# Spreading routing weights over the partitions: 54 TensorE products against transfers of a DRAM row

## The chip, the cores and the metric

One Trainium2 chip, all 8 cores. The kernel is one program, and each core runs it on its own 8 of 64 graphs with all of the weights. Nothing is exchanged between cores. The metric is the device time of one execution, in microseconds, of the slowest core.

## The reference, cut to what matters

`x` is (64 graphs, 128 nodes, 128 features). Four layers follow each other, each with a graph part and a mixture of experts, both with a residual on a layer norm of `x`:

```
x = x + L0_gnn(ln(x))   # attention masked by adj     x = x + L0_ffn(ln(x))   #  8 experts, hidden 512, relu
x = x + L1_gnn(ln(x))   # 2 convolutions, 4 LSTMs     x = x + L1_ffn(ln(x))   #  8 experts, hidden 128, gelu
x = x + L2_gnn(ln(x))   # attention over 256 edges    x = x + L2_ffn(ln(x))   # 16 experts, hidden 256, relu
x = x + L3_gnn(ln(x))   # hops split by adj           x = x + L3_ffn(ln(x))   #  8 experts, hidden 256, gelu
```

Every mixture picks two experts per token but is written densely:

```
top 2 of (token @ gate + bias)  ->  weights w[token, expert], zero for all others
out = sum over e of  w[:, e] * (act(token @ W1[e] + b1[e]) @ W2[e] + b2[e])
```

The change concerns the factor `w[:, e]`, which has one value per token and is needed by every hidden unit.

## The kernel before, in words

A core has 8 graphs in 2 groups ("sides") of 4, that is 512 tokens a side. Activations lie transposed: 128 features on the partitions, 512 tokens along the free dimension. Every wide TensorE product has 512 columns. To keep single precision with the faster fp32r type, an operand is split into a high part and a low rest, and a product is taken as three: high x high, low x high, high x low (L917 to L919 for the first matrix, L1069 to L1071 for the second).

A mixture runs over units k, each 128 hidden values of an expert: 4 units per expert in layer 0, 1 in layer 1, 2 in layers 2 and 3, so 32, 8, 32 and 16 units a side. For a unit: Up (three products into one of two PSUM banks of the side), Hid (L972, ScalarE: activation, PSUM to a work buffer in SBUF), Scale (L990, VectorE: times the weights of the expert, in SBUF in place), High (L1006, ScalarE: high half), Low (L1023, VectorE or GpSimd, half of the units each: the rest), Down (three products that accumulate in the side's fourth bank). Five buffers (NS) and two banks (UPS) let units overlap.

Scale needs the expert's weights of 512 tokens on all 128 partitions. They are the row e of `own_weights`, a transposed table with experts on the partitions. Spread (L946) makes them with one product: a selector column for e, broadcast to 128, times `own_weights`, gives the row on every partition of PSUM bank 2. There is one such product per expert and side, (8 + 8 + 16 + 8) x 2 = 80, and it waits until the last unit of the expert before is multiplied, because there is one bank.

Routing (11 ticks) makes the tokens' halves, the gates' logits, the two best, their weights, and at tick 8 a transposition of the table; at tick 9 ScalarE copies it to `own_weights` (L735) and at tick 10 VectorE forms a low half (L762). Tail adds the mixture's result to x.

The weights of experts come by DMA into three regions: `big` (layers 0 and 2), `mid` (LSTM, layer 3), `small` (layer 1). Split casts them to a high and a low part (L460, L469). The sync engine (SP) issues all transfers, from one list written by hand: x, constants, the experts of layer 0, the LSTM, the experts of layer 1 at once; then the experts of layer 2 when layer 0's last Down is done, those of layer 3 when the LSTM is done, then the output.

On every engine the instructions run in the order in which they were issued. One planner, `merged`, sets it for all: each row of stages offers its next tick, a tick has a cost per engine (COSTS, costs) and ticks that it needs, and the planner takes the one with the lowest rank, which is the planned start plus YIELD of that stage. DELAY puts off the first tick of a row, GAP spaces the ticks of parts, HOP is the assumed time between dependent ticks. Waits on semaphores are separate from this: a bad plan costs time, not correctness.

Of the kernel before, what the change touches and what calls it, by code (L numbers as in the profile page):

```python
# [21 lines left out]
P = 128  # L22
# [140 lines left out]
class Side:  # L163


    def __init__(self, chip, tag):
# [23 lines left out]
        self.state = [self.sb(f"state_{half}", [P, COLS // 2], F32R) for half in ("high", "low")]  # L190
        self.stats = self.sb("stats", [P, GB, 6])
# [27 lines left out]
class Stage:  # L219
# [26 lines left out]
    def pool(self, pool, t):  # L246
        pass
# [176 lines left out]
class Split(Stage):  # L424
# [4 lines left out]
    def __init__(self, weights, columns, scales=((0, COLS, 1.0),), pooled=lambda c: c % 2, tables=None):  # L429
# [4 lines left out]
        self.pooled = [bool(pooled(c)) for c in range(self.n)]  # L434
        self.loads_before = weights.loads
# [4 lines left out]
    chained = False  # L440

# [36 lines left out]
    def pool(self, pool, t):  # L478
        if t and self.pooled[t - 1]:
            self.low_half(pool, t - 1).then_inc(self.w.low_ready[1], 1)  # L480

# [189 lines left out]
class Routing(Stage):  # L671
# [7 lines left out]
    def __init__(self, side, norm, layer):  # L679
# [4 lines left out]
        self.weights_high = side.sem("weights_high_ready")  # L684
        self.top_step, self.exp_ready = side.sem("top_step"), side.sem("exp_ready")
# [36 lines left out]
    def act(self, act, t):  # L722
# [100 lines left out]
class Mixture:  # L823
# [5 lines left out]
    def __init__(self, chip, routing, split, former):  # L829
# [8 lines left out]
        self.experts = count_of(side, "mix_experts", layer.E)  # L838
# [14 lines left out]
        self.parts = [self.down, self.low, self.high, self.scale, self.hid, self.spread, self.up]  # L853
# [17 lines left out]
    def second(self, k):  # L871
        return slice((2 * k + 1) * P, (2 * k + 2) * P)

# [18 lines left out]
class Up(Part):  # L892
# [5 lines left out]
    def needs(self, k):  # L898
# [4 lines left out]
        if k >= mix.UPS:  # L903
            before.append((mix.hid, k - mix.UPS))
        return before

    def pe(self, pe, k):
# [6 lines left out]
        if k >= mix.UPS:  # L914
            pe.wait_ge(mix.hid_ready, mix.units + k - mix.UPS + 1)
# [6 lines left out]
class Spread(Part):  # L922


    def __init__(self, mixture):
        super().__init__(mixture)
        self.ticks = mixture.layer.E
# [21 lines left out]

class Hid(Part):  # L950
# [5 lines left out]
    def needs(self, k):  # L956
        mix = self.mix
        before = [(mix.up, k)]
        if k >= mix.NS:
# [6 lines left out]
    def act(self, act, k):  # L966
        mix = self.mix
        act.wait_ge(mix.up_ready, mix.units + k + 1)
        if k >= mix.NS:
# [6 lines left out]
class Scale(Part):  # L976
# [5 lines left out]
    def needs(self, k):  # L982
        mix = self.mix
        return [(mix.hid, k), (mix.spread, k // mix.layer.HT)]

    def dve(self, dve, k):
        mix = self.mix
        dve.wait_ge(mix.hid_ready, mix.units + k + 1)
        dve.wait_ge(mix.spread_ready, mix.experts + k // mix.layer.HT + 1)
# [958 lines left out]
def ticks_of(*stages):  # L1948
# [5 lines left out]
HOP = 0.4  # L1954
# [3 lines left out]
YIELD = {"biases.OutputBiases": 1.09, "chain00.Attention": -0.129, "chain00.Norm": -1.105,  # L1958
# [269 lines left out]
```

## Time and profile before

| | |
|---|---|
| median of 3 runs | 513.24 us (512.97 to 515.61) |
| time of the profiled execution | 513.02 us |
| its span, slowest core (2) | 511.3 us |
| spans of all cores | 505.7 to 511.3 us |
| mean granted TensorE clock, core 2 | 0.930 |
| HBM traffic of a core | 15.65 MB read, 0.52 MB written |

The span runs from the first to the last instruction of a core. An engine's busy time counts the stretches in which it has an instruction in work; TensorE's ends are modelled, and a product's duration is longer than the distance at which products follow each other. Granted clock 1.00 is TensorE's higher level (2.4 GHz), 0.5 the lower (1.2 GHz). "What ended the idle time" names the instruction that a waiting one was released by.

### The profile page before, as it was taken

The page shows a single profiled execution, that of the slowest core. Times are in us where ns is not written, and L with a number is a line of the kernel's source. Part 1 is how long each engine was busy: PE and PEld are TensorE (multiplying, and loading weights), DVE is VectorE, ACT ScalarE, POOL GpSimd, SP SyncE. Part 2 cuts the span into 40 slices and gives each one's busy share as a digit, 9 for nine tenths or more (in the row PEclk, how much of TensorE's full clock was granted, in tenths as well). Part 3 has the DMA queues.
Part 4 walks back from the last instruction along what each step waited for, and adds up shares of the span by engine and source line. Part 5 has one row for each costly group of instructions (what it writes and reads, how often), then busy time and mean ns, then how long its engine had stood idle before and what let it go on. Part 6 is the DMA issues. An engine that isn't in the chain of part 4 may idle for free.

```text
span 511.3 us, 8660 instructions; the slowest of 8 cores (505.7 to 511.3 us)
## 1 busy us (share of the span) xinstructions
PE 442.0 (86%) x2041; PEld 347.5 (68%) x2041; DVE 350.9 (69%) x881; ACT 350.0 (68%) x693; POOL 189.3 (37%) x188
## 2 busy tenths in 40 slices
PE   2748899999998787884889877999999999999996
PEld 2536686767876667773656755787888788667775
DVE  1786998987874456666576542677867857786774
ACT  2546899787894576653576824669787869866974
POOL 2553535264553001202124512056445545245243
PEclk9956999999998999885599996899999999999899
DMA  8950000000004600000400000000000000000001
GB/s 215 329 189 3 0 2 1 1 1 1 0 2 124 206 1 1 2 0 1 167 0 2 0 2 0 2 0 3 1 0 2 1 2 3 0 1 1 2 0 42
DMA packets 2929, 16.72 MB, mean 33 GB/s; under 512 B 321, under 2 KB 449, under 8 KB 1218
## 3 DMA queue, kind: packets, MB, share of 16 engines
q1 hardware_dynamic: 2882, 16.18, 9.8%
q8 instruction: 19, 0.31, 0.3%
q14 instruction: 28, 0.23, 0.2%
HBM read 15.65 MB, written 0.52 MB: 32 GB/s over the span
## 4 chain that ended last, share of the span: by engine, by line
PE 64%; DVE 12%; ACT 10%; issue 9%; POOL 2%; DMA 1%; DVEq 0%; POOLq 0%; ACTq 0%; SPq 0%
PE group_psum L917 7%; PE group_psum L919 7%; PE group_psum L918 7%; PE group_psum L1069 6%; PE group_psum L1070 6%; PE group_psum L1071 6%; PE group_psum L946 4%; PE group_psum L556 2%; PE group_psum L1306 2%; DVE group_work L990 2%; PE group_psum L1326 2%; DVE group_hid_low L1023 1%; ACT group_hid_high L1006 1%; ACT big_high L460 1%; PE group_psum L712 1%
## 5 line engine op out<-in xcount | busy, mean ns | idle before, releaser
L1023 POOL TENSOR_TENSOR group_hid_low<-group_work,group_hid_high 128x512 fp32r<-128x512 f32 x88 | 121.7, 1385 | 151.9 <-ACT group_hid_high L1006 151.8
L972 ACT ACTIVATE group_work<-group_psum,constants 128x512 f32<-128x512 f32 x176 | 117.7, 684 | 27.9 <-PE group_psum L1071 14.2
L990 DVE TENSOR_TENSOR group_work<-group_work,group_psum 128x512 f32<-128x512 f32 x176 | 116.0, 683 | 29.9 <-PE group_psum L946 16.4
L1006 ACT ACTIVATE group_hid_high<-group_work 128x512 fp32r<-128x512 f32 x176 | 106.0, 626 | 26.8 <-DVE group_work L990 25.6
L1023 DVE TENSOR_TENSOR group_hid_low<-group_work,group_hid_high 128x512 fp32r<-128x512 f32 x88 | 66.6, 758 | 21.0 <-ACT group_hid_high L1006 19.9
L917 PE MATMUL group_psum<-tokens_high,big_high 128*128 128x512 f32 x128 | 55.0, 429 | 1.2 <-ACT group_work L972 1.1
L1069 PE MATMUL group_psum<-group_hid_high,big_high 128*128 128x512 f32 x128 | 52.6, 411 | 3.5 <-DVE group_hid_low L1023 1.8
L918 PE MATMUL group_psum<-tokens_low,big_high 128*128 128x512 f32 x128 | 51.9, 405 | 0.0
L919 PE MATMUL group_psum<-tokens_high,big_low 128*128 128x512 f32 x128 | 51.8, 405 | 0.0
L1070 PE MATMUL group_psum<-group_hid_low,big_high 128*128 128x512 f32 x128 | 50.5, 394 | 0.0
L1071 PE MATMUL group_psum<-group_hid_high,big_low 128*128 128x512 f32 x128 | 50.3, 393 | 0.0
L469 POOL TENSOR_TENSOR big_low<-big_raw,big_high 128x512 fp32r<-128x512 f32 x16 | 22.3, 1402 | 65.3 <-ACT big_high L460 65.3
L946 PE MATMUL group_psum<-group_own_weights,selector 128*128 128x512 f32 x80 | 33.4, 420 | 4.3 <-DVE group_work L990 2.2
L523 ACT ACTIVATE group_work<-x_all,group_shift,group_rstd 128x128 f32<-128x128 f32 x64 | 26.3, 482 | 14.1 <-POOL group_shift L539 14.1
L1069 PEld LDWEIGHTS group_psum<-group_hid_high,big_high 128*128 128x128 f32 x128 | 24.1, 188 | 13.1 <-issue 8.2
L917 PEld LDWEIGHTS group_psum<-tokens_high,big_high 128*128 128x128 f32 x128 | 24.9, 195 | 9.1 <-issue 3.9
L919 PEld LDWEIGHTS group_psum<-tokens_high,big_low 128*128 128x128 f32 x128 | 24.9, 194 | 6.2
L918 PEld LDWEIGHTS group_psum<-tokens_low,big_high 128*128 128x128 f32 x128 | 25.0, 195 | 5.1 <-issue 0.2
L1071 PEld LDWEIGHTS group_psum<-group_hid_high,big_low 128*128 128x128 f32 x128 | 24.1, 188 | 5.6
L1070 PEld LDWEIGHTS group_psum<-group_hid_low,big_high 128*128 128x128 f32 x128 | 24.1, 188 | 5.1 <-issue 0.5
L556 PE MATMUL group_psum<-constants,group_work 128*128 128x128 f32 x72 | 17.7, 350 | 9.9 <-DVE group_work L1475 6.4
L946 PEld LDWEIGHTS group_psum<-group_own_weights,selector 128*128 128x128 f32 x80 | 15.0, 188 | 14.2 <-issue 11.4
(282 smaller groups left out, 884.7 us busy)
## 6 DMA issues: line engine op xcount, KB each, us to landing
big_raw<-in_experts SPq DMA_DIRECT2D x8, 1024.0 KB, 13.7
mid_raw<-in_lstm SPq DMA_DIRECT2D x2, 1024.0 KB, 22.5
mid_raw<-in_experts SPq DMA_DIRECT2D x2, 1024.0 KB, 7.9
small_raw<-in_experts SPq DMA_DIRECT2D x1, 1024.0 KB, 26.2
constants<-in_constants SPq DMA_DIRECT2D x1, 972.5 KB, 7.7
x_all<-in_x SPq DMA_DIRECT2D x2, 256.0 KB, 5.8
out<-x_all SPq DMA_DIRECT2D x2, 256.0 KB, 2.1
constants<-in_constants SPq DMA_DIRECT2D x1, 359.0 KB, 5.8
```

Source lines behind the costliest of these rows:

```text
L556: mm = pe.transpose(tile_of(fill.psum, b), tile_of(source, b), chip.const("ident"))
L917: pe.matmul(bank, w.high[:, mix.first(k)], high_x, start=True, stop=False)
L918: pe.matmul(bank, w.high[:, mix.first(k)], low_x, start=False, stop=False)
L919: pe.matmul(bank, w.low[:, mix.first(k)], high_x, start=False, stop=True).then_inc(mix.up_ready, 1)
L946: pe.matmul(mix.side.spread[:, :], chip.selector[:, e:e + 1].to_broadcast([P, P]), chip.own_weights[mix.g][:, :], start=True, stop=True).t ...
L972: act.activation(mix.hidden(k), mix.side.up[k % mix.UPS][:, :], mix.layer.act, bias=self.chip.const(f"b1_{mix.layer.n}")[:, k:k + 1]).then ...
L990: dve.tensor_tensor(mix.hidden(k), mix.hidden(k), mix.side.spread[:, :], ALU.mult).then_inc(mix.scaled_ready, 1)
L1006: act.activation(mix.halves(k)[0], mix.hidden(k), ACT.Copy).then_inc(mix.high_ready, 1)
L1023: return engine.tensor_tensor(low, mix.hidden(k), high.bitcast(F32), ALU.subtract)
L1069: pe.matmul(bank, w.high[:, mix.second(k)], high, start=False, stop=False)
L1070: pe.matmul(bank, w.high[:, mix.second(k)], low, start=False, stop=False)
L1071: pe.matmul(bank, w.low[:, mix.second(k)], high, start=False, stop=(k == mix.K - 1)).then_inc(mix.down_ready, 1)
```

## The change

1. `spread_by_pe` experts of a mixture are still spread by a product: 1 in layer 0, all 8 in layer 1, 2 in layers 2 and 3. That leaves (1 + 8 + 2 + 2) x 2 = 26 products and removes 54 (the few words of the change say 52).
2. For the other experts a new part, Rows, works on SP. Routing copies the table's rows for the experts to `work[5]` on ScalarE (all layers). Tick 0 stores them to a DRAM tensor. Each later tick reads one row of it with a step of 0 over 128 partitions into one of 4 ring buffers of the side (each 128 x 512, 256 KB), once the multiplication of the expert four before is done.
3. The rings lie in `small_raw` (side 0) and `small_high` (side 1). So the load of layer 1's experts now waits for the last Scale of layer 0, and the first row of layers 2 and 3 waits for the last Down of layer 1, on both sides.
4. For these experts Hid writes its result into its own PSUM bank; Scale reads it there, multiplies by the ring's row and writes the work buffer. The wait for a free work buffer moves from Hid to Scale, and Up waits for Scale, not Hid, to have its bank free.
5. The bulk loads become ticks of a stage (Load) that the planner orders on SP with the rows. The planner has a fifth resource, D, for transfers. HOP, YIELD, DELAY and GAP have new values throughout (about 90, 20 and 5 numbers, left out below).

```diff
+            act.activation(self.side.work[5][0:E, :], self.turned_weights.psum[0:E, :], ACT.Copy).then_inc(self.rows_ready, 1)
...
             dve.wait_ge(self.weights_high, self.n + 1)
+            dve.wait_ge(self.rows_ready, self.n + 1)
...
-        self.experts = count_of(side, "mix_experts", layer.E)
+        self.spread_by_pe = layer.E if layer.n == 1 else 1 if layer.HT == 4 else 2
+        self.experts = count_of(side, "mix_experts", self.spread_by_pe)
...
+    def by_dma(self, k):
+        return k // self.layer.HT >= self.spread_by_pe
+
+    def raw_hidden(self, k):
+        return self.side.up[k % self.UPS][:, :] if self.by_dma(k) else self.hidden(k)
...
-            pe.wait_ge(mix.hid_ready, mix.units + k - mix.UPS + 1)
+            pe.wait_ge(mix.scaled_ready if mix.by_dma(k - mix.UPS) else mix.hid_ready, mix.units + k - mix.UPS + 1)
...
+class Rows(Part):
+    RING = 4
+    def costs(self, t):
+        return [("D", 1.2)]
...
+    def sp(self, sp, t):
+        mix = self.mix
+        if t == 0:
+            sp.wait_ge(mix.routing.rows_ready, mix.routing.n + 1)
+            sp.dma_start(self.held, mix.side.work[5][0:mix.layer.E, :]).then_inc(self.stored, 16)
+            return
+        e = mix.spread_by_pe + t - 1
+        if t == 1:
+            sp.wait_ge(self.stored, 16 * (self.stores + 1))
+            for user in mix.small_before:
+                sp.wait_ge(user.down_ready, user.units + user.K)
+        if self.freed[e]:
+            former, k = self.freed[e]
+            sp.wait_ge(former.scaled_ready, former.units + k + 1)
+        sp.dma_start(self.ring[self.slots[e][0]], self.held[e:e + 1, :].to_broadcast([P, COLS]))\
+            .then_inc(self.filled[self.slots[e][0]], 16)
...
-        act.activation(mix.hidden(k), mix.side.up[k % mix.UPS][:, :], mix.layer.act,
+        act.activation(mix.raw_hidden(k), mix.side.up[k % mix.UPS][:, :], mix.layer.act,
...
+        if mix.by_dma(k):
+            slot, filled = mix.rows.slots[k // mix.layer.HT]
+            dve.wait_ge(mix.rows.filled[slot], filled)
+            if k >= mix.NS:
+                dve.wait_ge(mix.down_ready, mix.units + k - mix.NS + 1)
+            dve.tensor_tensor(mix.hidden(k), mix.raw_hidden(k), mix.rows.ring[slot], ALU.mult)\
+                .then_inc(mix.scaled_ready, 1)
+            return
...
-                load(small, ins["experts1"], splits[1])
-
-                for mixture in (first, second):
-                    sp.wait_ge(mixture.down_ready, mixture.units + mixture.K)
-                load(big, ins["experts2"], splits[2])
-
-                for lstm in lstms:
-                    sp.wait_ge(*lstm.done)
-                load(mid, ins["experts3"], splits[3])
+                for stage, t in order:
+                    stage.sp(sp, t)
```

## Rows read from the trace of the kernel before

**Rows 1.** The page's part 1: busy us, share of the span, instructions.
```profile
PE 442.0 (86%) x2041; PEld 347.5 (68%) x2041; DVE 350.9 (69%) x881; ACT 350.0 (68%) x693; POOL 189.3 (37%) x188
```
**Rows 2.** Windows: length, busy us per engine, granted clock, DMA share, GB/s.
```profile
16.00:32.00 16.00, 11.16 (x41) 8.93 (x41) 12.87 (x24) 10.16 (x24) 9.91 (x8) 0.84 0.99 330
32.00:48.00 16.00, 10.02 (x33) 7.49 (x33) 12.97 (x64) 6.07 (x15) 4.91 (x6) 0.52 0.04 17
42.00:160.00 118.00, 112.26 (x486) 85.64 (x485) 96.89 (x210) 95.75 (x185) 57.26 (x51) 0.98 0.00 1
160.00:320.00 160.00, 124.33 (x639) 100.87 (x640) 89.42 (x269) 91.63 (x209) 31.70 (x38) 0.86 0.12 40
320.00:448.00 128.00, 126.66 (x600) 101.68 (x599) 95.80 (x235) 99.81 (x180) 57.23 (x49) 0.98 0.00 1
448.00:511.00 63.00, 57.79 (x249) 43.22 (x247) 42.46 (x100) 44.05 (x78) 25.75 (x24) 0.97 0.03 9
```
**Rows 3.** TensorE's waits: total us, times, longest; 42 to 160, then 320 to 511.
```profile
PE group_psum L1069 <- DVE group_hid_low L1023: 1.6, 3, 0.7
PE group_psum L917 <- ACT group_work L972: 1.1, 4, 0.3
...
PE group_psum L946 <- DVE group_own_weights L762: 1.2, 2, 0.8
```
**Rows 4.** Groups by line: busy us, mean ns of one, idle before and its enders.
```profile
L946 PE MATMUL group_psum<-group_own_weights,selector 128*128 128x512 f32 x80 | 33.4, 420 | 4.3 <-DVE group_work L990 2.2 <-DVE group_own_weights L762 1.8
...
L972 ACT ACTIVATE group_work<-group_psum,constants 128x512 f32<-128x512 f32 x176 | 117.7, 684 | 27.9 <-PE group_psum L1071 14.2 <-PE group_psum L919 12.3
L1006 ACT ACTIVATE group_hid_high<-group_work 128x512 fp32r<-128x512 f32 x176 | 106.0, 626 | 26.8 <-DVE group_work L990 25.6 <-issue 0.4
L460 ACT ACTIVATE small_high<-small_raw 128x512 fp32r<-128x512 f32 x4 | 2.5, 620 | 0.0
L735 ACT ACTIVATE group_own_weights<-group_psum 128x512 fp32r<-128x512 f32 x8 | 4.7, 588 | 0.0
L1412 ACT ACTIVATE group_psum<-group_psum 128x512 f32<-128x512 f32 x2 | 1.1, 562 | 0.0
...
L990 DVE TENSOR_TENSOR group_work<-group_work,group_psum 128x512 f32<-128x512 f32 x176 | 116.0, 683 | 29.9 <-PE group_psum L946 16.4 <-ACT group_work L972 11.8 <-issue 0.2
```
**Rows 5.** Timeline of TensorE: start, us, instruction.
```profile
381.03 0.40 PE L1071 MATMUL group_psum<-group_hid_high,big_low 128*128 128x512 f32 x1
381.26 0.62 PE L946 MATMUL group_psum<-group_own_weights,selector 128*128 128x512 f32 x2
381.72 0.40 PE L1069 MATMUL group_psum<-group_hid_high,big_high 128*128 128x512 f32 x1
```
**Rows 6.** Window of L946 alone: length, TensorE busy (count), granted clock, DMA share, GB/s.
```profile
320.00:440.00 120.00, 12.79 (x32) 0.98 0.01 1
```
**Rows 7.** VectorE's largest group by line from 440 to 511.
```profile
L990 DVE TENSOR_TENSOR group_work<-group_work,group_psum 128x512 f32<-128x512 f32 x34 | 22.1, 681 | 5.8 <-PE group_psum L946 5.4 <-ACT group_work L972 0.3
```
**Rows 8.** Transfers: KB each, us to landing; then their issue on SP, ns min/median/max.
```profile
small_raw<-in_experts SPq DMA_DIRECT2D x1, 1024.0 KB, 26.2
x_all<-in_x SPq DMA_DIRECT2D x2, 256.0 KB, 5.8
out<-x_all SPq DMA_DIRECT2D x2, 256.0 KB, 2.1
...
L2098 SPq DMA_DIRECT2D big_raw<-in_experts x8: 328/550/1983, 3.7 to 159.6; - x8
```
**Rows 9.** By line: ns min/median/max, first and last start; layer 1's products, layer 2's first multiplications.
```profile
L1069 PE MATMUL group_psum<-group_hid_high,small_high x16: 388/432/476, 262.9 to 298.2; 128*128 128x512 f32 x16
L990 DVE TENSOR_TENSOR group_work<-group_work,group_psum x6: 679/682/687, 330.7 to 335.8; 128x512 f32<-128x512 f32 x6
```
**Rows 10.** Timeline of TensorE, first and last of seven starts.
```profile
474.41 0.77 PE L917 MATMUL group_psum<-tokens_high,mid_high 128*128 128x512 f32 x1
...
477.12 0.57 PE L1069 MATMUL group_psum<-group_hid_high,mid_high 128*128 128x512 f32 x1
```

More of the change, by code:

```diff
@@ L246, in pool @@
     def pool(self, pool, t):
+        pass
+    def sp(self, sp, t):
         pass
@@ L434, in __init__ @@
         self.pooled = [bool(pooled(c)) for c in range(self.n)]
+        self.load = None
         self.loads_before = weights.loads
@@ L440, with needs @@
     chained = False
+    def needs(self, t):
+        return [(self.load, t * self.w.pieces // self.n)] if self.load and t < self.n else []
     def costs(self, t):
@@ L903, in needs @@
         if k >= mix.UPS:
-            before.append((mix.hid, k - mix.UPS))
+            before.append((mix.scale if mix.by_dma(k - mix.UPS) else mix.hid, k - mix.UPS))
         return before
@@ L926, in __init__ @@
         super().__init__(mixture)
-        self.ticks = mixture.layer.E
+        self.ticks = mixture.spread_by_pe
     def costs(self, e):
@@ L947, in pe, with __init__, tick, costs @@
                   chip.own_weights[mix.g][:, :], start=True, stop=True).then_inc(mix.spread_ready, 1)
+class Rows(Part):
+    RING = 4
+    def __init__(self, mixture):
+        super().__init__(mixture)
+        mix, side = mixture, mixture.side
+        layer = mix.layer
+        dma = range(mix.spread_by_pe, layer.E)
+        self.ticks = 1 + len(dma) if dma else 0
+        self.ring = side.rows_ring
+        self.filled = [side.sem(f"rows_filled{slot}") for slot in range(self.RING)]
+        self.stored = side.sem("rows_stored")
+        self.slots, self.freed = {}, {}
+        if dma:
+            self.held = self.chip.nc.dram_tensor(f"{side.tag}rows{layer.n}", (layer.E, COLS), F32, kind="Internal").ap()
+            self.stores = count_of(side, "row_stores", 1)
+            first = count_of(side, "rows_spread", len(dma))
+            for n, e in enumerate(dma, first):
+                self.slots[e] = n % self.RING, 16 * (n // self.RING + 1)
+                self.freed[e] = side.slot_freed.get(n % self.RING)
+                side.slot_freed[n % self.RING] = mix, (e + 1) * layer.HT - 1
+    def tick(self, e):
+        return e - self.mix.spread_by_pe + 1
+    def costs(self, t):
+        return [("D", 1.2)]
+    def needs(self, t):
+        mix = self.mix
+        if t == 0:
+            return [(mix.routing, 9)]
+        before = [(self, 0)]
+        freed = self.freed[mix.spread_by_pe + t - 1]
+        if freed:
+            before.append((freed[0].scale, freed[1]))
+        if t == 1:
+            before += [(user.down, user.K - 1) for user in mix.small_before]
+        return before
+    def sp(self, sp, t):
+        mix = self.mix
+        if t == 0:
+            sp.wait_ge(mix.routing.rows_ready, mix.routing.n + 1)
+            sp.dma_start(self.held, mix.side.work[5][0:mix.layer.E, :]).then_inc(self.stored, 16)
+            return
+        e = mix.spread_by_pe + t - 1
+        if t == 1:
+            sp.wait_ge(self.stored, 16 * (self.stores + 1))
[6 more added lines that the diff above has]
+            .then_inc(self.filled[self.slots[e][0]], 16)
@@ L958, in needs @@
         before = [(mix.up, k)]
-        if k >= mix.NS:
+        if k >= mix.NS and not mix.by_dma(k):
             before.append((mix.down, k - mix.NS))
@@ L983, in needs @@
         mix = self.mix
+        if mix.by_dma(k):
+            full = [(mix.down, k - mix.NS)] if k >= mix.NS else []
+            return [(mix.hid, k), (mix.rows, mix.rows.tick(k // mix.layer.HT))] + full
         return [(mix.hid, k), (mix.spread, k // mix.layer.HT)]
@@ L2003, in merged @@
     order, ended = [], {}
-    free = {engine: 0.0 for engine in "PAVG"}
+    free = {engine: 0.0 for engine in "PAVGD"}
     rows = list(rows)
@@ L2044, in program @@
         small = Weights(chip, "small", 2 * LAYERS[1].K * P, 1)
+        for side, region in zip(chip.sides, (small.raw[:, :], small.high[:, :].bitcast(F32))):
+            side.rows_ring = [region[:, n * COLS:(n + 1) * COLS] for n in range(Rows.RING)]
         layer_one = LayerOneTables(chip)
```

44 lines of the change are left out of this document (34 added, 10 removed), and 51 rows, old and new, of tables (DELAY, YIELD).

## The prediction

> **What bounds the kernel now.** I read the page's busy shares first. TensorE is busy for 442 of 511 us, VectorE and ScalarE for 351 and 350, GpSimd for 189 [rows 1]. A share is only a mean over stages, so I went on to the windows, where the reader is to see two kinds of stretch [rows 2]. In the stretches that mix experts TensorE is busy for 112.3 of 118 us (42 to 160), 126.7 of 128 (320 to 448) and 57.8 of 63 (448 to 511), while ScalarE has 99.8 and VectorE 95.8 of the 128. Between 160 and 320 (the LSTM, the edges, layer 1) it has 124.3 of 160, ScalarE 91.6 and VectorE 89.4, and no engine is full: that is a chain of short dependent steps. Then the waits of TensorE: from 320 to 511 the largest entry is 1.2 us, from 42 to 160 it is 1.6 us [rows 3]. So mixing is bound by TensorE's own queue, and work taken from that queue there is worth its slot.
>
> **What a slot is.** The groups give 420 ns for a spreading product (L946) [rows 4]. That is its length in the pipeline, not its price. In the timeline the products start at 381.03, 381.26 (a row of two spreading ones) and 381.72: 0.23 us, then 0.46 us for the two [rows 5]. The price is thus 0.23 us at the full clock. Read by its duration the saving would be 54 x 0.42 = 22.7 us, which is an error of almost a factor two; I go by starts.
>
> **What is removed.** By the diff layer 0 keeps 1 expert of 8 on TensorE, layers 2 and 3 keep 2 (of 16 and 8), layer 1 all 8. For two groups of graphs that leaves 2 + 4 + 4 + 16 = 26 of 80, so 54 go (14 in layer 0, 28 in layer 2, 12 in layer 3; the title's 52 is two short of what the code does). The window from 320 to 440 holds all 32 of layer 2 [rows 6]; those of layers 0 and 3 lie in 42 to 160 and from 440, so all of them in full stretches. Layer 1's 16 stay. 54 x 0.23 = 12.4 us. The idle time ahead of L946 that ends in L990 is 2.2 us in all [rows 4], mostly of layer 1, where every unit has such a product; I take 0.5 us for the removed ones (bounds 0 and 2.2). In the last layer the multiplication waits 5.4 us, 7 times, for a spreading product [rows 7], and ScalarE then waits for it; that wait goes, but TensorE has other products meanwhile, so I count nothing more (bounds 0 and 5.4).
>
> **What is added on ScalarE and VectorE.** Each of 8 routings gets one more copy PSUM to SBUF (8 or 16 rows of 512), for which the nearest row is L735, 588 ns [rows 4]. The half of the weights on VectorE (L762) now waits for that copy too, and the first spreading product of each mixture waits for L762. The planner's costs for routing are unchanged, so its order leaves no room for the copy. Queued behind the waiting product on TensorE are other products, and it already waited for L762 four times, 1.8 us [rows 4]. Bounds: 0 where the product comes late enough, 8 x 0.6 = 4.8 us if every one is due; I take the four that already waited, 4 x 0.6 = 2.4 us. The multiplication (L990, 683 ns) has the same shape and again one operand in PSUM and one in SBUF; the activation (L972, 684 ns) now writes PSUM, and a row with 512 columns from PSUM to PSUM has 562 ns against the 588 of L735 [rows 4]. Neither engine is full, so I count 0 (bounds 0 and -1).
>
> **What is added on the queues.** A side of a layer stores its weight rows to DRAM once and then fetches 7, 14 or 6 rows, each a 256 KB write into SBUF: 54 fetches, 13.8 MB, and 6 stores. The nearest rows are the stores of x, 256 KB in 2.1 us, and its loads, 5.8 us beside the loads of the start; the sync engine issues one in 0.33 to 0.55 us (once 1.98) [rows 8]. Four ring slots per side let a fetch start three experts ahead. With both sides mixing a unit comes every 2 x 6 x 0.23 = 2.8 us per side, so a layer of 2 units per expert has 3 x 2 x 2.8 = 17 us for a fetch of at most 5.8 us plus issue, layer 0 has 33 us. The DMA engines have a share of 0.00 in both long mixing stretches [rows 2]. The first fetch of a side waits for the store: 2 x (0.55 + 2.1) = 5.3 us, at worst 2 x (0.55 + 5.8) = 12.7, behind 4 units on the old way, which last 5.6 us if the side is alone and 11 us if not. Taken: 0; bounds 0 and 6 x (12.7 - 5.6) = 43 us, which is far, and near 0 by the store of x.
>
> **Where those transfers spread.** The load of the start runs at 330 GB/s, a share of 0.99 on 16 DMA engines [rows 2], so 20.6 GB/s for each; a fetch that stayed on one engine would take 256 KB / 20.6 = 12.7 us, still under the 17 us for a refill of one side but not for two sides (54 x 12.7 = 686 us of queue). That is a rival below. The Trainium skill, DMA: Bandwidth & Descriptors, "Why a DMA increments its semaphore by 16 and not by 1", says that the slowest dimension of each access pattern that is not 1 picks the number of engines, up to sixteen. Here it is the 128 partitions, so by that rule the rival does not occur.
>
> **What is moved.** Layer 1's experts (1 MB) were loaded at the start in 26 us [rows 8], last in the queue and in nobody's way. Now they wait for the last multiplication of layer 0 (before 160 us, where the load of layer 2's experts is triggered [rows 8]) because their buffers are the rings. Their casts (4 on ScalarE, 2.5 us [rows 4], and 2 each on VectorE and GpSimd) leave a full stretch and enter the one from 160, where ScalarE is idle for 68 of 160 us [rows 2]. Their user's first Down is at 262.9, its first Up about 15 us earlier [rows 9]: some 80 us of cover, cost 0; without the cover, at least those 2.5 us. The bulk loads of layers 2 and 3 keep their triggers but stand in one queue with the fetches; the queue is free of fetches between the layers. In the other direction, layer 2's fetches wait for the last products of layer 1 on both sides, at 298.2; the first multiplication of layer 2 is at 330.7 [rows 9], and 4 units go first on the old way. 32 us of cover.
>
> **A bank held longer.** Up's products for unit k+2 now wait for the multiplication of unit k, not for its activation. One cycle of a bank is 0.69 (three products) + 0.68 + 0.68 = 2.1 us, plus one foreign operation in each of two queues (0.63 and 0.69) 3.4 us. Two banks allow 5.6 us when both sides mix, and 2.8 when one mixes alone. So it costs 0 with both, up to (3.4 - 2.8) / 2 = 0.3 us a unit alone. Most units run beside the other side's work, so I take 0; the bound is 136 units x 0.3 = 41 us.
>
> **The new order.** HOP, YIELD, DELAY and GAP change throughout, and I can't read an instruction stream from them. TensorE's free time between 160 and 320 is 160 - 124.3 = 35.7 us [rows 2]; that an order can give or take a sixth of it, 6 us, is an estimate. Taken: 0.
>
> **Sum.** The profiled execution has a span of 511.3 us and a time of 513.02, 0.2 below the median of 513.24 (both in the table of the profile before), so one stands for the other. 513.0 - 12.4 - 0.5 + 2.4 = 502.5, so I say 502.
>
> **The clock.** The granted clock is 0.98 where TensorE is full (42 to 160, 320 to 448), 0.52 in 32 to 48 where it is busy for 10.0 of 16 us [rows 2]; at the lower level a product starts every 0.43 us: 474.41 to 477.12 holds six such steps [rows 10]. If one gap like that came in each of the three mixed layers, at 7 products x 0.2 us, the sum would rise by 4.2 us; since TensorE stays full, I take 0. The Trainium skill, TensorE: Matmul & The Clock Gate, "What's actually happening", says that the throttled state is the default and activity lifts it. By that rule a change that thins TensorE's work may cost clock; by the rows the queue closes up instead of thinning, and the sum stands.
>
> **Rivals.**
> - The slots come free but are not used: the first row of a mixture is late or the copy in the routing is due everywhere (4.8 instead of 2.4), and later waits eat half of the rest. 513.0 - 6 + 2.4 = 509. For it: ScalarE is busy for 78% of 320 to 448, in one queue for both sides. Against: it is idle for the other 28 us.
> - The order also closes gaps between 160 and 320: 502.5 - 6 = 496. For it: 36 us lie there. Against: they are a chain.
> - The held bank. Where one side mixes alone every unit costs 0.3 us more. It eats the 10.5 us of gain from 35 such units on; with 60 of the 136 the time is 502.5 + 18 = 520. For it: the last units of a layer have no partner. Against: the order can put other products in a stall's place; L917's waits for the activation are 1.1 us in 42 to 160 [rows 3].
> - A fetch does not run on sixteen engines, or its trigger stands behind a wait of the other side (the queue is in order, both sides in one): each of 54 would have to be exposed by 0.2 us to cost all; at 0.5 us each 502.5 + 27 = 529.
>
> **Chances.** Forecast (498 to 506) 0.50; slots unused 0.16; order gains 0.20; held bank 0.10; late fetches 0.04. A measurement of this kernel can tell 0.5%, 2.6 us: faster is below 510.7. Faster: 0.50 + 0.20 + a third of 0.16, rounded up, = 0.76; same 0.11; slower 0.13. Range 493 to 511: it holds the forecast, nearly all of the gain by order and most of the unused slots, and leaves out the two slow cases and the ends.
>
> **What would show it.** L946 x26 and, in the mixing stretches, TensorE still full with 54 products fewer; the span of layers 2 and 3 shorter by about 9 us, layer 0 by 3. L917 waiting for the multiplication (L990's successor) for more than 5 us would show the held bank; VectorE waiting for a DMA would show late fetches; a fetch is to land in 2 to 3 us. A granted clock under 0.98 in the mixing windows, or a longer 160 to 320, would make the number wrong by another road.

## The result

The kernel after takes 506.9 us (median of 5), the kernel before 513.0 us in the same comparison: ratio 0.9876, 95% interval 0.9855 to 0.9898, so 6.1 us or 1.2% faster. One execution of 535 us, with the four cores of one die at a clock of 0.81, is not part of that ratio.

The page of the kernel after, its parts 1 and 4 (the chain that ended last) and a line of the fetches in part 6 (one side's 27; the other side's 27 have the same 3.8 us); they answer to [rows 1] and [rows 8]:

```profile
PE 433.8 (86%) x1987; PEld 337.3 (67%) x1987; DVE 359.3 (71%) x881; ACT 356.1 (70%) x701; POOL 190.0 (38%) x188
PE 57%; DVE 14%; ACT 13%; issue 11%; POOL 4%; DMA 1%; DVEq 1%; ACTq 0%; SPq 0%; POOLq 0%
small_raw<-group_rows SPq DMA_DIRECT2D x27, 256.0 KB, 3.8
```

TensorE has 2041 - 1987 = 54 instructions fewer and is busy for 8.2 us less, and the span fell by 5.9 (511.3 to 505.4). 54 slots of 0.23 us are 12.4 us, so about half of what was taken away did not come out of the span. Only 2.3 us of it are idle time by this page (505.4 - 433.8 against 511.3 - 442.0); the rest lies within the busy time, which counts a product to its end and so also holds the short gaps between starts and the products at the lower clock. The second line has PE at 57%, with VectorE and ScalarE at 27% together; before, they had 64 and 22:

```profile
PE 64%; DVE 12%; ACT 10%; issue 9%; POOL 2%; DMA 1%; DVEq 0%; POOLq 0%; ACTq 0%; SPq 0%
```

The windows of the kernel after (columns as in [rows 2]):

```profile
42.00:160.00 118.00, 108.30 (x479) 81.53 (x477) 97.02 (x205) 97.43 (x191) 51.91 (x47) 0.96 0.14 32
160.00:320.00 160.00, 134.08 (x679) 108.45 (x678) 96.89 (x297) 101.41 (x222) 39.91 (x44) 0.87 0.15 48
320.00:420.00 100.00, 98.54 (x443) 76.57 (x444) 80.31 (x159) 81.38 (x142) 46.74 (x40) 1.00 0.27 74
420.00:450.00 30.00, 21.57 (x101) 15.85 (x100) 19.73 (x67) 15.82 (x34) 14.38 (x15) 0.77 0.00 1
450.00:505.00 55.00, 48.41 (x212) 36.94 (x211) 40.84 (x82) 43.35 (x76) 22.96 (x19) 0.99 0.23 68
```

Two things are to be seen against [rows 2]. From 160 to 320 TensorE is busy for 134.1 us, not 124.3: the new order puts more mixing beside the LSTM. And there is a new hole: from 420 to 450 it has 21.6 of 30 us, at a granted clock of 0.77; before, 320 to 448 was full but for 1.3 us.

The layers start and end at other places. This table has, as a mean over the eight cores of the profiled execution, the start of the first or last product of each layer's second matrix (L1071 before, L1186 after), read from the line's view for each core; the last two columns are experiments told below (54 products left out of the kernel before; 54 put back into the kernel after):

```
                       before   after    e1_no_products   h2_products_back
layer 0, last           157.6   175.7        156.6             176.8
layer 1, first          260.2   234.0        259.4             235.2
layer 2, first          332.2   320.2        331.4             321.5
layer 2, last           442.4   419.2        437.4             425.3
layer 3, first          446.0   451.5        441.1             456.9
layer 3, last           504.1   497.9        497.0             505.1
```

Up to the first product of layer 2 the kernel after gains 12.0 us; from there to the end it takes 177.7 us where the kernel before took 171.9, with 40 products fewer in that part. Mixing layer 2 takes 99.0 us and not 110.2, but then 32.3 us pass before layer 3's second products start, not 3.6.

### The profile page after: what moved, and what is told of

It is laid out like the page before. It is cut to its first block, busy times and chain, and to the rows that moved or that the text cites. A ratio compares the mean times of both kernels' runs of the same rounds, so it can differ in the third digit from the quotient of the medians.

```text
span 505.4 us, 8642 instructions; the slowest of 8 cores (501.1 to 505.4 us)
## 1 busy us (share of the span) xinstructions
PE 433.8 (86%) x1987; PEld 337.3 (67%) x1987; DVE 359.3 (71%) x881; ACT 356.1 (70%) x701; POOL 190.0 (38%) x188
## 4 chain that ended last, share of the span: by engine, by line
PE 57%; DVE 14%; ACT 13%; issue 11%; POOL 4%; DMA 1%; DVEq 1%; ACTq 0%; SPq 0%; POOLq 0%
PE group_psum L961 6%; PE group_psum L1184 6%; PE group_psum L962 5%; PE group_psum L963 5%; PE group_psum L1185 5%; PE group_psum L1186 5%; ACT group_hid_high L1121 3%; DVE group_work L1101 3%; PE group_psum L1421 2%; ACT group_psum L1076 2%; ACT group_work L556 2%; PE group_psum L1441 2%; PE group_psum L589 2%; PE group_psum L746 2%; PE group_psum L1427 1%
## 5 line engine op out<-in xcount | busy, mean ns | idle before, releaser
L1076 ACT ACTIVATE group_psum<-group_psum,constants 128x512 f32<-128x512 f32 x136 | 88.2, 657 | 16.2 <-PE group_psum L963 14.7
L1138 DVE TENSOR_TENSOR group_hid_low<-group_work,group_hid_high 128x512 fp32r<-128x512 f32 x88 | 72.6, 830 | 14.2 <-ACT group_hid_high L1121 13.4
L961 PE MATMUL group_psum<-tokens_high,big_high 128*128 128x512 f32 x128 | 56.4, 440 | 4.6 <-DVE group_work L1101 4.0
L1101 DVE TENSOR_TENSOR group_work<-group_psum,small_high 128x512 f32<-128x512 f32 x68 | 45.9, 687 | 14.6 <-ACT group_psum L1076 12.3
L1101 DVE TENSOR_TENSOR group_work<-group_psum,small_raw 128x512 f32<-128x512 f32 x68 | 45.5, 684 | 11.4 <-ACT group_psum L1076 9.8
L1186 PE MATMUL group_psum<-group_hid_high,big_low 128*128 128x512 f32 x128 | 50.4, 393 | 0.0
L556 ACT ACTIVATE group_work<-x_all,group_shift,group_rstd 128x128 f32<-128x128 f32 x64 | 26.3, 483 | 12.9 <-POOL group_shift L572 12.8
L477 POOL TENSOR_TENSOR big_low<-big_raw,big_high 128x512 fp32r<-128x512 f32 x16 | 21.0, 1317 | 35.4 <-ACT big_high L468 35.4
L1184 PEld LDWEIGHTS group_psum<-group_hid_high,big_high 128*128 128x128 f32 x128 | 24.0, 188 | 12.7 <-issue 8.1
L1105 DVE TENSOR_TENSOR group_work<-group_work,group_psum 128x512 f32<-128x512 f32 x40 | 26.3, 681 | 8.5 <-PE group_psum L990 8.1
L1076 ACT ACTIVATE group_work<-group_psum,constants 128x512 f32<-128x512 f32 x40 | 26.4, 679 | 6.2 <-PE group_psum L963 5.9
L1186 PEld LDWEIGHTS group_psum<-group_hid_high,big_low 128*128 128x128 f32 x128 | 24.0, 188 | 5.7
```

What stands on the lines that cost most here:

```text
L556: act.activation(tile_of(side.xn, b), chip.graph(self.g, b), ACT.Identity, bias=side.shift[:, b:b + 1], scale=side.rstd[:, b:b + 1]).then_ ...
L961: pe.matmul(bank, w.high[:, mix.first(k)], high_x, start=True, stop=False)
L1076: act.activation(mix.raw_hidden(k), mix.side.up[k % mix.UPS][:, :], mix.layer.act, bias=self.chip.const(f"b1_{mix.layer.n}")[:, k:k + 1]). ...
L1101: dve.tensor_tensor(mix.hidden(k), mix.raw_hidden(k), mix.rows.ring[slot], ALU.mult)\
L1138: return engine.tensor_tensor(low, mix.hidden(k), high.bitcast(F32), ALU.subtract)
L1184: pe.matmul(bank, w.high[:, mix.second(k)], high, start=False, stop=False)
```

## The experiments

**The products alone, and the copy alone.** Both keep the order of the kernel before.

```diff
 e1_no_products (before.py, Spread.pe; the multiplication uses the last row made: wrong weights)
+        if e >= mix.made:        # made = 1, 8, 2, 2 experts
+            return
 e2_copy (before.py, Routing.act and .dve)
+            act.activation(self.side.work[5][0:E, :], self.turned_weights.psum[0:E, :], ACT.Copy).then_inc(self.rows_ready, 1)
+            dve.wait_ge(self.rows_ready, self.n + 1)
```

> The kernel before in its own order, with the 54 spreading products left out and nothing put in their place: the multiplications of these experts use the last row that was spread (the weights are wrong, no operation but the products goes). Theory A (a product is worth its slot of 0.23 us in TensorE's queue, and the order then decides what is kept): 54 x 0.23 = 12.4 us less, plus up to 2 us of waits, so 498 to 501 us. Theory B (TensorE's slots turn into idle time, because ScalarE and VectorE set the pace, so removal alone brings only what was measured, about 6 us): 505 to 508 us. By the duration in the groups (0.42 us each) it would be 490 us.

> The kernel before in its own order, with only the routing's extra copy on ScalarE (8 or 16 rows of 512) and VectorE's wait for it, 8 times. The prediction took 2.4 us (bounds 0 and 4.8): 515.4 us. Theory A: 1 to 3 us more. If the copy explains what was missing from the gain it would have to be 5 us or more.

Measured: e1_no_products 507.1 us against 512.4 (ratio 0.9891, 0.9852 to 0.9930), 5.3 to 5.6 us less: the time of Theory B, not of A (whether by B's reason is tested next). Taking 54 products from a queue that was full, with nothing added and nothing moved, brings 0.10 us a product, not 0.23. e2_copy: 513.8 against 512.4 (1.0019, 0.9993 to 1.0045): some 1 us, not to be told from nothing.

The slowest core of e1_no_products has this part 1:

```profile
PE 429.2 (85%) x1987; PEld 334.6 (66%) x1987; DVE 351.1 (70%) x881; ACT 348.1 (69%) x693; POOL 189.6 (38%) x188
```

TensorE is busy for 442.0 - 429.2 = 12.8 us less, as much as the slots say, but its span is only 6.6 us shorter (504.7): it is idle for 6.2 us more. The table says where. In e1_no_products layer 0 ends 1.0 us earlier (14 x 0.23 = 3.2 were removed), layer 2's mixing is 4.2 us shorter (28 x 0.23 = 6.4), and from layer 2's last to layer 3's last product 2.1 us (12 x 0.23 = 2.8). In layer 2 the granted clock is 1.00 on all cores with the products and without them (333 to 442 us before, 332 to 437 in e1_no_products), so there the clock does not take back what is missing. TensorE's waits in e1_no_products from 42 to 505 us show on whom it now waits within mixing (its L1072, L918 and L975 are L1069, L917 and L972 of before):

```profile
PE group_psum L1072 <- DVE group_hid_low L1026: 4.1, 5, 1.4
PE group_psum L918 <- ACT group_work L975: 3.0, 8, 0.8
PE group_psum L1072 <- POOL group_hid_low L1026: 2.5, 6, 0.7
```

Three lines of the kernel before, 42 to 511 us:

```profile
PE group_psum L917 <- ACT group_work L972: 2.2, 6, 0.8
PE group_psum L1069 <- DVE group_hid_low L1023: 2.0, 5, 0.7
...
PE group_psum L1069 <- POOL group_hid_low L1023: 1.8, 5, 0.6
```

The waits of the second product for VectorE's low half have doubled, and all three together have grown by 3.6 us. Of the 4.1 us, 3.6 lie in 42 to 160 us, that is in layer 0, whose products brought the least (before, [rows 3]: 1.6 us). This is one core of one execution each, and the view does not see waits that hide within busy time. How full an engine is does not say where the waits come: VectorE is fullest from 80 to 96 us (15.75 of 16 us before), and no wait for its low half falls there in either kernel.

**The other engines made lighter.** Is it their pace that keeps the slots? From the sixth unit of each mixture on, f0_before_light lets activation, multiplication, high and low half work on 256 of 512 columns (so most hidden values are not computed anew), with all 80 products; f3_both_light does so in e1_no_products. The other two shorten one operation in e1_no_products.

```diff
+        n = COLS // 2 if k >= mix.NS else COLS       # COLS // 4 in f1 and f2
-        dve.tensor_tensor(mix.hidden(k), mix.hidden(k), mix.side.spread[:, :], ALU.mult)
+        dve.tensor_tensor(mix.hidden(k)[:, 0:n], mix.hidden(k)[:, 0:n], mix.side.spread[:, 0:n], ALU.mult)
...  (f0, f3: Hid, High and Low likewise; f1: High alone; f2: this one alone)
```

> The kernel before in its own order with all 80 products. From the sixth unit of every mixture on, the activation, the multiplication, the high and the low half work on 256 of 512 columns (the other half of each buffer keeps older values); TensorE does all it did. Theory C (what the removal of 54 products freed was soaked up by waits on the steps of ScalarE, VectorE and GpSimd between the first and the second product of a unit): TensorE is not alone the bound even in the kernel before, so this gains some us: 503 to 510. Theory D (TensorE alone is the bound of mixing): within 2 us of the kernel before.

> As the light kernel before, and the 54 spreading products left out too. Theory C: with the other engines' steps short a removed product is worth its slot: 10 to 13 us less than the light kernel before. Theory D' (a removed product is never worth more than about 0.1 us, for instance because the clock takes back what it gives): 5 to 7 us less than it, as it was without the lightening.

> 54 products left out as before (507 us), and only ScalarE's high half is shorter: 128 of 512 columns from the sixth unit on, some 0.3 us less for each of 136 units. Theory C with ScalarE as the pace: 501 to 504 us. With VectorE as the pace, or none of them: 505 to 507.

> 54 products left out (507 us), and only VectorE's multiplication is shorter: 128 of 512 columns from the sixth unit on, some 0.4 us less each. Theory C with VectorE as the pace: 500 to 504 us; else 505 to 507. Equal gains here and for the high half would say that it is the length of the chain through both and not one queue.

Measured, against 512.7 us: f0 510.3 (0.9947, 0.9914 to 0.9981), f3 501.4 (0.9776, 0.9722 to 0.9831), f2 505.1 (0.9844, 0.9778 to 0.9910), f1 512.0 (0.9994, 0.9964 to 1.0024). With the other engines light 54 products are worth 510.3 - 501.4 = 8.9 us, with the true load 5.6. The 8.9 lies between what Theory C (10 to 13) and Theory D' (5 to 7) gave, and the intervals of these two prices overlap. Two finer measures part them. The spans as a mean over the eight cores and over all executions behind the ratios, good to less than 1 us, fall by 6.4 us with the true load (509.1 to 502.7) and by 9.6 with the light one (505.9 to 496.4). And layer 2's mixing, which is the same on all eight cores to some 0.2 us, falls by 4.2 us with the true load and by 6.0 with the light one (109.6 to 103.6), nearly the full 6.4, at a granted clock of 1.00 in all four kernels. So the load of ScalarE, VectorE and GpSimd holds back a part, some 3 us over the kernel. The other 3 us of the 12.4 are not accounted for; f3's clock is a little lower than f0's (one minus the clock, times the span, is 38.4 us against 36.9), which goes with 1.5 of them.

The same halving, with all products in place, brings only 2.4 us, just outside of what either theory gave (503 to 510 us, or within 2 us) and with an interval of 1 to 4, so f0 does not part C from D by itself. Layer 2's mixing is 0.6 us shorter by it: there TensorE was nearly alone the bound of the kernel before, but with little in reserve behind it. Over the whole kernel the clock blurs this price, as the same product of one minus the clock and the span rises from 34.7 to 36.9 us.

One engine alone does not explain it: f2 gains 2 us on e1_no_products with overlapping intervals, and f1, which should have gained or done nothing, is 5 us slower than it. That is not the accident of one core: the mean over the cores and executions is 4.9 us longer as well. It goes with a lower granted clock (0.926 against 0.932 in the mean, 3.3 of the 4.9 us by the product above), and layer 2's mixing is 1.3 us longer at a clock of 1.00. Over the kernel the low half on VectorE, an operation that was not touched, takes 840 ns in the mean where it took 768 (more on it in the last section). So in a fixed order a shorter operation can cost time; which of the two comes first, no run shows.

**Numbers and structure exchanged.** The whole of HOP, YIELD, DELAY and GAP is swapped between the two kernels.

```diff
 e3_old_numbers: after.py                e4_new_numbers: before.py
-HOP = 0.43 ... (numbers of after)       -HOP = 0.4 ... (numbers of before)
+HOP = 0.4  ... (numbers of before)      +HOP = 0.43 ... (numbers of after)
```

> The kernel after with the planner's numbers (HOP, YIELD, DELAY, GAP) of before; rows and loads have none and so go as early as their needs allow. Everything of the change but the new order. Theory A: the old numbers were fitted to other costs, so they can lose a few us anywhere; if the structure itself is sound and the order of after only has a hole between layers 2 and 3, this is 500 to 508 us with no idle stretch of TensorE over 3 us around 420 to 450. Theory B (transfers or held banks cost the missing 5 us in any order): 506 to 515 us with waits of L961 for L1101 well above the 4.6 us of after.

> The kernel before with the planner's numbers of after (no rows, no loads among the stages): the new order alone. Theory A: the new numbers carry the hole between layers 2 and 3 with them and fit the 80 products badly: 515 to 525 us. If the new numbers are by themselves better than the old it is under 511 us, and the gain of the change is partly theirs.

Measured: e3 564.9 us (1.1000, 1.0951 to 1.1048), e4 598.8 us (1.1666, 1.1616 to 1.1716), both far outside of what either theory gave. The numbers fit one structure only. The swaps can't tell what the new order is worth, and "a few us anywhere" was too small by a factor of ten. In e3 TensorE waits for the multiplication more than twice as long as in after (4.6 us, below):

```profile
PE group_psum L961 <- DVE group_work L1101: 10.8, 13, 3.7
```

The longest of these waits is a late row, a case of the last rival: VectorE waits for it, and TensorE for VectorE. It is the only one in e3; the other 7.1 us end in the multiplication for other reasons.

```profile
56.92 0.69 DVE L1101 TENSOR_TENSOR group_work<-group_psum,small_raw 128x512 f32<-128x512 f32 x1 [3.12 <-DMA small_raw<-group_rows]
57.76 0.77 PE L961 MATMUL group_psum<-tokens_high,big_high 128*128 128x512 f32 x1 [3.67 <-DVE group_work L1101]
```

**The products put back into the kernel after, and the fetches taken out.** These keep its order.

```diff
 h2_products_back (after.py, Down.pe, behind mix.wait_low; the result is not used)
+        if mix.by_dma(k) and k % mix.layer.HT == 0:
+            e = k // mix.layer.HT
+            pe.matmul(mix.side.spread[:, :], chip.selector[:, e:e + 1].to_broadcast([P, P]),
+                      chip.own_weights[mix.g][:, :], start=True, stop=True)
 e7_few_fetches (after.py, Rows.sp; Scale waits for the first filling only: wrong weights)
+        if t > self.RING:
+            return
```

> The kernel after with 54 spreading products put back on TensorE, each ahead of the second products of its expert's first unit, where it waits for nothing more; their result is used by nobody, the transfers stay. It prices a product's slot in the new order. At 0.23 us each 506.9 + 12.4 = 519 us. As their removal from the old order brought 5.6 us (0.10 each), the same here gives 512 to 513 us; then removed products and new order do not add up to more than the measured 6 us, and the new order brings nothing by itself. If it is under 509 us, the new order carries the gain and the products hardly any.

> The kernel after with only the first four fetches of a row per mixture and side: 24 instead of 54, later experts are multiplied by the rows of earlier ones and wait for no new ones. If the transfers cost anything (late rows, or a slower VectorE: its low half takes 830 ns on average against 758 before), it is 2 us or more faster than the 506.9 us of after. Theory (the transfers are covered): 505.5 to 507.5 us.

Measured: h2 514.9 us against 513.5 (1.0020, 0.9998 to 1.0041); e7 505.8 us (0.9859, 0.9831 to 0.9886). Against the 506.9 us of after, 54 products cost 8.0 us in the new order (7.4 by the difference of the ratios, 8.1 in the mean over cores and executions), 0.15 each, between the two values expected. And with them in place all else in the change (new order, copy, 54 fetches, activations in PSUM) brings nothing: 1.0 to 1.4 us slower, with an interval that touches no change. So the gain of the change is the products, priced at 0.15 instead of 0.23 us. The fetches cost little: e7 without 30 of them is 1.1 us faster, within both intervals, and 0.3 us in the mean over cores and executions. The other 24 were not taken out.

The waits of TensorE in the kernel after, whole span, with the columns of [rows 3]; the two entries left out after the first belong to the setup of the edges (8.8 us, once) and to routing (4.9 us):

```profile
PE group_psum L589 <- ACT group_work L556: 13.8, 4, 6.2
...
PE group_psum L961 <- DVE group_work L1101: 4.6, 8, 1.2
PE group_psum L990 <- DVE group_work L1105: 4.3, 7, 1.1
PE group_psum L1184 <- DVE group_hid_low L1138: 3.5, 5, 1.5
```

The first has the hole. The view of the chain that ended last has these pieces between 422 and 435 us (start, us, what; the small ones are left out):

```profile
422.87 1.59 POOL mid_low L477
...
424.56 2.15 POOL mid_low L477 x2
...
427.45 0.65 POOL group_var_eps L1252
...
428.25 1.01 POOL group_rstd L1255
429.26 0.89 POOL mid_low L477
...
430.45 0.21 POOL group_var_eps L565
...
430.79 1.02 POOL group_rstd L568
...
432.30 0.50 ACT group_work L556
...
432.94 1.62 PE group_psum L589 x4
```

and TensorE, then VectorE and GpSimd beside it, from the timelines:

```profile
423.86 2.84 PE L2015 MATMUL group_psum<-constants,group_work 128*128 128x128 f32 x24
432.94 1.60 PE L589 MATMUL group_psum<-constants,group_work 128*128 128x128 f32 x4 [6.23 <-ACT group_work L556]
...
438.25 0.63 PE L962 MATMUL group_psum<-tokens_low,mid_high 128*128 128x512 f32 x1
438.67 0.63 PE L963 MATMUL group_psum<-tokens_high,mid_low 128*128 128x512 f32 x1
...
426.58 1.46 DVE L477 TENSOR_TENSOR mid_low<-mid_raw,mid_high 128x512 fp32r<-128x512 f32 x1
427.96 0.67 DVE L2034 TENSOR_TENSOR x_all<-x_all,group_psum 128x512 f32<-128x512 f32 x1
...
429.71 0.38 DVE L545 BATCH_NORM_AGGREGATE group_means<-group_stats 128x2 f32<-128x6 f32 x4
...
429.23 1.26 POOL L477 TENSOR_TENSOR mid_low<-mid_raw,mid_high 128x512 fp32r<-128x512 f32 x1
430.45 0.20 POOL L565 TENSOR_TENSOR group_var_eps<-group_means,norm_eps 128x4 f32<-128x4 f32 x1
```

TensorE idles for 6.2 us in one piece, and the products that follow start every 0.42 us, at the lower clock. What it waits for is the step from one side's graph part of layer 3 (its last products are L2015) to that side's mixing: residual (L2034), norm (L545, L565, L556), routing. The other side has nothing to mix either, since its mixing of layer 2 has just ended, at 422 us. In the kernel before, the first side's graph part comes far ahead of the other side's last products of layer 2 (444.6 us on that core), and those fill the same step. These are the graph part's products from 390 to 425 us, before and then after:

```profile
L1893 PE MATMUL group_psum<-hop_parts,group_work x8: 483/484/486, 410.7 to 413.7; 128*128 128x384 f32 x8
L2008 PE MATMUL group_psum<-hop_parts,group_work x8: 485/486/486, 419.1 to 423.1; 128*128 128x384 f32 x8
```

The casts of layer 3's weights (L477) explain less of the hole than the chain suggests, since it puts an instruction that follows directly upon another down to that one, whatever its input needed. L2034's input is done at 423.86 + 2.84 = 426.70, and it starts 1.3 us later, behind a cast on VectorE; L565's is done at 430.09, and it starts 0.4 us later, behind a cast on GpSimd. By these starts the casts hold up 1.7 of the 6.2 us, an estimate. What it would bring to cast these chunks elsewhere, or to put the graph part of layer 3 earlier, was not tried.

**Other orders.** Both are the complete kernel after with other values of the numbers, found by a random search on an estimate from the planner's costs.

```diff
-HOP = 0.43 ... (numbers of after)
+HOP = 0.441 ... (k1_order; nearly all of the 110 YIELDs and 28 DELAYs differ; k4_order likewise)
```

> The kernel after, complete, with other numbers for the planner only (found by a random search on an estimate of the order's length from the planner's costs, 15 us shorter by it than the order of after; the estimate missed the orders measured so far by 5 us or so against each other). If the order decides (the new one leaves the hole between layers 2 and 3), some of it comes true: 492 to 503 us. If the order of after is near what this structure can do: 504 to 512 us.

> As the other one, from another start of the search: by the same estimate 11 us shorter than the order of after. If such estimates carry over: 496 to 505 us; if not, 505 to 515 us.

Measured: k1 518.6 us (1.0116, 1.0081 to 1.0151), k4 517.4 us (1.0076, 1.0045 to 1.0106). Both are slower than before, so the estimate does not carry over in steps this small: it promised 15 us for k1 and 11 for k4 and was wrong by 27 and 22. Neither beats the kernel after. In k1 the waits for a norm's output are longer still, and the first and last product of layer 2 (327.4 and 428.3 in the mean) are both later than in after (320.2 and 419.2):

```profile
PE group_psum L589 <- ACT group_work L556: 16.5, 6, 5.2
...
PE group_psum L961 <- DVE group_work L1101: 6.1, 6, 2.3
```

## Why the prediction was right or wrong

The direction was right and 506.9 us lies in the range of 493 to 511, but the forecast of 502 promised a gain nearly twice the 6.1 us measured. The time lies 1 us above the forecast's own range (498 to 506), between it and the rival of the unused slots (509). Of that rival's mechanism one half came true, that later waits eat into the slots; the other, late rows and a copy that is due everywhere, did not.

- **What bounds the kernel.** TensorE's queue, as said: halving the column work of the other engines from the sixth unit on brings 2.4 us. But "work taken from that queue there is worth its slot" is the step that failed. The argument read only who is full, not how far behind the next one is. [rows 3] has few waits because the queue is full of other work; once work is removed the same steps on VectorE, ScalarE and GpSimd come up as waits. With their load halved 3 us more come out; what holds the last 3 to 4 of the 12.4 us stays open. The sign that the prediction named, TensorE still full with 54 products fewer, did not appear: it is idle for 6.2 us more in e1_no_products.
- **What a slot is.** The pitch of 0.23 us in [rows 5], and not the 420 ns of [rows 4], was the right upper bound: nothing measured came above it. The term 12.4 + 0.5 us measured 5.6 us in the old order, 8.0 in the new one, 8.9 with light neighbours (6.4, 8.1 and 9.6 in the mean over cores and executions).
- **The copy.** 2.4 us were taken; measured 1.0 with an interval that holds 0. Mis-sized, in the other direction.
- **The transfers.** Taken 0; 30 of the 54 measured 1.1 us, not to be told from 0. They land in 3.8 us and not in 2 to 3, still far under the 17 us of cover, and in the kernel after VectorE never waits for a fetched row in the listed waits. The one-engine rival (12.7 us) did not occur: the median is 3.8 us, the longest 6.2. The Trainium skill, DMA: Bandwidth & Descriptors, "Why a DMA increments its semaphore by 16 and not by 1", has sixteen engines for a pattern whose slowest dimension is 128; the 3.8 us agree.
- **What is moved.** Layer 1's load was issued at 172.8 us and took 6.0 us, its casts ran from 185.5 to 194.0, its first Up started at 212.2: covered, with 18 us and not 80, since the new order starts layer 1 some 35 us earlier.
- **The held bank.** Up waits 4.6 us, 8 times, for the multiplication, just under the 5 us named as the sign; it is on the list and not the cause. Its share was not isolated: no run has the new order with the activation in SBUF.
- **The order.** Taken 0, and the sum of order, copy, transfers and bank is 1.0 to 1.4 us slower, not to be told from 0 by the interval (1.6 us in the mean over cores and executions). But it is made of two large parts: 10.7 us gained up to the first product of layer 2, and 11.7 us lost from there on (h2_products_back against before, which have the same products: 321.5 to 505.1 is 183.6 us against 171.9). "6 us, an estimate" for what an order can give or take was too small on either side, and in e3 and e4 by a factor of ten and more.
- **The clock.** Taken 0. Summed over the windows, one minus the granted clock times the length is 35 us before and 33 us after in the mean of the cores: no net change, but on the core shown 7 us of it now lie in the hole (420 to 450 us at 0.77), where it was 0.98 before. A clock under 0.98 in a mixing window was a sign that the prediction named.
- **The sum.** With measured terms: 513.0 - 8.0 + 1.4 = 506.4 us. That it comes within 0.5 of the measured median is no check, as both terms go over the same run (from before to h2_products_back, and from there to after); only the two medians of the kernel before, 513.0 and 513.5, make the difference. Terms measured apart, 513.0 - 5.6 + 1.0 for the products and the copy in the old order, give 508.4: the 1.5 us down to 506.9 are what this old order does not tell.

## What to carry to other kernels

A full queue prices removed work only up to the point where the next engine's chain shows through: work out the pitch, take it as the upper bound, and look at how full the second and third engine are in the same windows; here, with ScalarE busy for 78% and VectorE for 75% of the window from 320 to 448 us, a slot of 0.23 us was worth 0.10 to 0.15. To price a part of a change that comes with a new order, keep the order fixed and take the part out of one kernel, then put it into the other: two runs gave what no swap of numbers could. And ask of a new order whether one side's step between two mixtures still has the other side's mixing beside it; where the two come together, as at 427 us here, there is a hole with nothing to fill it.

## What the hardware showed that was not expected

The activation with PSUM as source and target takes 657 ns in the mean of 136, against 684 for the same with SBUF as target ([rows 4]), 27 ns less; in the kernel after itself the 40 that still write SBUF take 679. The Trainium skill, PSUM — Partial Sum Buffer, "Specifications (TRN2)", has ScalarE's write as faster to PSUM than to SBUF; the row agrees. VectorE's low half went the other way, from 758 to 830 ns in the mean (88 of them), with the same shape and place.

```profile
L1076 ACT ACTIVATE group_psum<-group_psum,constants 128x512 f32<-128x512 f32 x136 | 88.2, 657 | 16.2 <-PE group_psum L963 14.7
L1138 DVE TENSOR_TENSOR group_hid_low<-group_work,group_hid_high 128x512 fp32r<-128x512 f32 x88 | 72.6, 830 | 14.2 <-ACT group_hid_high L1121 13.4
```

The mean hides what happens. By line, before and then after (ns min/median/max), the usual one did not change:

```profile
L1023 DVE TENSOR_TENSOR group_hid_low<-group_work,group_hid_high x88: 654/691/1771, 53.9 to 503.6; 128x512 fp32r<-128x512 f32 x88
L1138 DVE TENSOR_TENSOR group_hid_low<-group_work,group_hid_high x88: 654/688/1779, 53.3 to 497.1; 128x512 fp32r<-128x512 f32 x88
```

There are more long ones. Of those that stand alone in the timeline, 4 of 84 take over 1 us before, 13 of 75 after and 14 of 84 in f1_high_light. During the long ones GpSimd has a 512-column operation of its own in work for 86% of the time before and 72% after, during those under 0.75 us for 16%. It is not the fetches: e7_few_fetches has 831 ns with 30 fewer. That the two engines hinder each other is likely by this, but no run keeps them apart.

Cores with the same program and load differ in span and in clock. In f0_before_light, from the view of all cores:

```profile
core 0: 513.0 us, clock 0.912
core 2: 500.4 us, clock 0.938
```

The metric is the slowest core, which lies 2.0 to 3.8 us above the mean of the eight, by kernel, in the mean of the executions. So up to 1.8 us of a difference between two kernels can come of the worst core alone; the mean of the cores is the steadier measure. The odd result of f1_high_light is not of this kind, as its mean is as much longer as its slowest core.
